# The fp16 high half of the feed-forward sums: cast on VectorE in every batch instead of on ScalarE

### What is the reference?

```python
def _expert_ffn(h, wi_w, wo_w, A, Bm):              # F = 1024, D = 256, R = 16
    inter = jnp.einsum('bsd,fd->bsf', h, wi_w)
    lora = jnp.einsum('bsr,fr->bsf', jnp.einsum('bsd,rd->bsr', h, A), Bm)
    inter = jax.nn.relu(inter + lora)
    return jnp.einsum('bsf,df->bsd', inter, wo_w)
...
h = _layernorm(x) * (1 + ca) + sa
x = x + ga * attention(h)                           # 16 heads of 64, 64 features
h = _layernorm(x) * (1 + cb) + sb
x = x + gb * (v0 * _expert_ffn(h, ..., A0, B0) + v1 * _expert_ffn(h, ..., A1, B1))
```

### What does the change do?

The flag `spare` is passed as true at every call in the code of ScalarE and of VectorE. In every batch ScalarE then leaves out its cast at L1044 and waits for the sum's semaphore before it overwrites the buffer of the first rectified product, and VectorE casts right after the sum, behind a wait for its own sum. In ScalarE's order a unit's cast came one unit later than VectorE's sum; on VectorE it comes directly behind that sum.

```diff
@@ ScalarE, iteration(), three calls
                     for back, u in units[0]:
-                        unit(i + 1 - back, u, spare=not att and back == 1)
+                        unit(i + 1 - back, u, spare=True)
...
```

### Where does the old version spend its time?

One profiled execution on the slowest core, in us unless ns is written; L12 is line 12 of the kernel. 1 busy time (PEld: TensorE's weight loads), 2 busy tenths in 40 slices (PEclk: granted clock), 3 DMA queues, 4 the chain that ended last, 5 costly groups with the idle time before them and its releaser, 6 DMA issues.

```text
span 1055.0 us, 18696 instructions
## 1 busy us (share of the span) xinstructions
PE 886.2 (84%) x6824; PEld 567.9 (54%) x6824; DVE 656.4 (62%) x1367; ACT 542.1 (51%) x877; POOL 487.5 (46%) x408
## 2 busy tenths in 40 slices
PE   4577988989988975987988988998988998998777
PEld 4233544545455452665566476475575575674544
DVE  3547355253543524578779769778777778787533
ACT  3444535354353435443865655845846747647422
POOL 3325234142341415435566475664664755755613
PEclk9798999999999986898999999999999999999899
DMA  6600000000000000010000000001001000001000
GB/s 240 183 2 20 2 21 1 20 20 0 20 0 0 1 1 1 1 36 32 1 2 31 27 0 30 25 0 41 14 2 52 0 30 25 0 30 25 1 25 21
DMA packets 11719, 25.83 MB, mean 24 GB/s; under 512 B 2050, under 2 KB 6154, under 8 KB 11682
## 3 DMA queue, kind: packets, MB, share of 16 engines
q1 hardware_dynamic: 11682, 25.34, 7.3%
HBM read 21.12 MB, written 4.22 MB: 24 GB/s over the span
## 4 chain that ended last, share of the span: by engine, by line
issue 25%; PE 24%; DVE 22%; POOL 14%; ACT 10%; DMA 1%; SPq 1%; POOLq 0%; DVEq 0%; ACTq 0%
POOL kexp L428 5%; PE bank L571 4%; PE bank L603 3%; POOL wkp_s L428 3%; PE bank L816 3%; POOL work L491 3%; PE bank L832 3%; DVE work L1404 2%; DVE stats L1152 2%; PE bank L625 2%; DVE qsum L1407 2%; PE bank L562 2%; PE bank L775 2%; ACT wkp_s L957 1%; POOL w L428 1%
## 5 line engine op out<-in xcount | busy, mean ns | idle before, releaser
L428 POOL TENSOR_TENSOR wkp_s<-sq_f,wkp_s 128x512 f16<-128x512 f32 x64 | 87.2, 1362 | 93.1 <-DVE wkp_s L1196 93.1
L428 POOL TENSOR_TENSOR w<-work,w 128x512 f16<-128x512 f32 x64 | 77.6, 1213 | 86.7 <-ACT w L1065 86.7
L1206 DVE TENSOR_REDUCE kdg<-sq_f 128x8 f32<-128x512 f32 x64 | 43.7, 683 | 109.3 <-ACT sq_f L966 109.1
L571 PE MATMUL bank<-wk_s,hT 128*128 128x512 f16 x384 | 96.6, 389 | 10.0 <-ACT sq_f L966 5.4
L603 PE MATMUL bank<-kexp,xhat 128*128 128x512 f16 x384 | 91.8, 390 | 11.0 <-POOL kexp L428 11.0
L562 PE MATMUL bank<-hT,wq_s 128*128 (+1 forms) x384 | 99.5, 398 | 0.0
L832 PE MATMUL bank<-featT,scores 128*128 128x256 f16 x768 | 87.7, 273 | 9.6 <-ACT scores L1069 8.9
L796 PE MATMUL bank<-xhat,wi_s 128*128 128x512 f16 x384 | 93.3, 379 | 2.4 <-DVE z_s L1513 1.4
L816 PE MATMUL bank<-wo_s,kexp 128*128 128x256 f16 x768 | 89.6, 275 | 5.9 <-DVE wk_s L1447 4.1
L571 PE MATMUL bank<-wkp_s,hT 128*128 128x512 f16 x384 | 94.5, 382 | 0.0
L428 POOL TENSOR_TENSOR kexp<-scores,kexp 128x1024 f16<-128x1024 f32 x32 | 68.0, 2142 | 52.1 <-issue 42.8
(11 more groups left out here) (166 smaller groups left out, 1844.4 us busy)
## 6 DMA issues: line engine op xcount, KB each, us to landing
x_in<-in_L_attn_x SPq DMA_DIRECT2D x16, 512.0 KB, 3.4
out_x<-xhat SPq DMA_DIRECT2D x8, 512.0 KB
row_a<-rows_scratch SPq DMA_DIRECT2D x8, 256.0 KB, 3.5
hT<-in_wmod SPq DMA_DIRECT2D x1, 1536.0 KB, 7.9
hT<-in_wk_t SPq DMA_DIRECT2D x1, 1024.0 KB, 9.2
featT<-in_L_attn_Wk SPq DMA_DIRECT2D x1, 1024.0 KB, 11.0
kexp<-in_L_attn_Wq SPq DMA_DIRECT2D x1, 1024.0 KB, 11.7
kexp<-in_wi_t SPq DMA_DIRECT2D x1, 1024.0 KB, 13.2
```

Source lines behind the costliest of these rows:

```text
L428: return pool.tensor_tensor(out, value, hi, ALU.subtract)
L571: op = pe.matmul(dst[:, :], hT[:, b, st, c, j * P:(j + 1) * P], w[:, mv, c, half * T:(half + 1) * T], start=(a == 0 and c == 0), stop=(a = ...
L1206: dve.tensor_reduce(kdg[s % 2][:, :], heads(sq_f[s % 2][:, :]), AX.X, ALU.add).then_inc(s_kdg, 1)
```

### What were the times without the change?

| what | value |
|---|---|
| median of 3 runs | 1054.25 us (1049.4 to 1059.76) |
| profiled execution | 1057.16 us, span 1055.0 us |
| TensorE matmul busy | 886.2 us, 84% of the span |
| VectorE busy | 656.4 us, 62% |
| ScalarE busy | 542.1 us, 51% |
| GpSimd busy | 487.5 us, 46% |
| GpSimd low halves of the feed-forward sums (L428, kexp<-wk_s) | 64, 76.6 us busy, mean 1202 ns |
| ScalarE copy of transposed weights (L1069) | 64, 66.1 us busy |

### What did the forecast say?

The prediction took VectorE and GpSimd taking turns to bound the middle step, at 9.7 us against 8.86. About 2 us more in each of seven batches, 12 us with some absorbed, gave 1066 us, range 1040 to 1086.

### What happened to the run time?

New time over old: 1.018, so slower.

The changed kernel took 1072.78 us (median of 4 runs, 1069.89 to 1075.41) against 1053.43 us before (median of 4, 1049.4 to 1059.76), a ratio of 1.018 with a 95% interval of 1.012 to 1.0235. On another chip, later, it was 1.0141 (1.01 to 1.0182). The change makes the kernel slower, by 1.8% on the first chip and 1.4% on the second.

What follows compares the result with a forecast made beforehand.

Steps and rivals of the forecast that it cites:

- ScalarE's relief: In the feed-forward loop, dropping a 0.638 us cast takes about 0.5 us per cast off ScalarE's part.
- Taking turns with GpSimd: In feed-forward steps, VectorE's cast waits for a running GpSimd operation: 0.84 us seen against 0.428 us, some 0.4 us wait.
- the middle step: Middle feed-forward step: 7.27 plus 1.28 plus 0.42 plus 0.7 us makes 9.7 us against 8.86, 0.8 us more.
- some absorbed: Over seven batches of about 2 us each, part of the added time vanishes, leaving 12 us in all.
- that still fits: Middle step: three undisturbed casts raise VectorE from 6.56 by 1.28 to 7.84 us, within the step's 8.86 us.
- The net figure: 0.5 us more in a middle step and its two neighbours, and 0.5 us where last casts precede output products.
- strongest case for the other side: ScalarE bounds the loop, casts fall into GpSimd's gaps: 24 us back, 1030 us; faster by over 1% had chance 0.2.

### Why was the prediction right?

**The cause.** The change is slower because VectorE's time paces the steps with feed-forward units, and a cast there holds VectorE for 0.81 us, of which 0.43 us are work and 0.38 us are waits for GpSimd. Two of these steps together took 16.33 us with no cast in either engine and 19.47 us with the cast on VectorE, 3.14 us more for 3.59 us more of VectorE's busy time. With a reduction of 0.42 us in the cast's place, on half of the columns, which no GpSimd operation stretches, the kernel was at 1.0047 of the kernel before (1.001 to 1.0084), beside 1.0141 (1.01 to 1.0182) for the changed kernel on the same chip. So about two thirds of the loss hang on the time above the undisturbed cast's.

**The sum, by iteration.** All times here are of iterations in which TensorE's clock was full throughout. The kernel before takes 73.65 us. With the cast in neither engine it is 72.59 us, 1.06 us less: that is ScalarE's relief. Eight reductions of 0.42 us in the cast's place, 3.36 us of VectorE time, bring it to 74.59 us, which is 2.00 us. Full-width reductions, 5.49 us, bring it to 75.66 us, 3.07 us. The changed kernel's casts, 6.50 us with their waits, bring it to 76.25 us, 3.66 us. In these three kernels the loop pays 56 to 60% of what VectorE is given, whether it is work or waiting (in two that made the high half ahead of the sum, from PSUM, it paid 29% of 3.80 us and 54% of 5.93 us). Plain work takes 0.94 us more than the relief gives, and the waits add 1.66 us: together the 2.60 us that the change costs.

**Taking turns with GpSimd.** The prediction said that the cast waits for a GpSimd operation already under way. It does: of the 56 added casts 45 took longer than 0.45 us, and each of these ended 0.28 or 0.29 us after a GpSimd operation; one took 1.44 us. The Trainium skill, in "SBUF — State Buffer", section "Who interferes with whom", says that the port pair that VectorE and GpSimd share is an exclusive lock, held for the whole instruction, and that casts in a two-port mode take it, operations with two SBUF inputs clash with GpSimd's reads, and reductions never do. The traces agree on all three: casts of up to 1.44 us against 0.43, a two-input operation of 1.67 against 0.68, and 56 reductions between 420 and 421 ns.

**The size of a step.** The prediction put the middle step at 9.7 us if all three casts took turns, as the sum of GpSimd's time and of the VectorE operations that take turns with it. The step took 9.95 us against 8.86. The figure is near, but the sum behind it is not what fills the step: with full-width reductions, which never took turns, the same step took 9.82 us, with GpSimd busy for 6.72 us and VectorE for 9.05 (6.81 and 9.03 in the changed kernel). What was then expected net was 0.5 us in each of three steps and 0.5 us in the step where the last casts precede the output products, 2 us a batch. The three steps grew by 0.9, 1.1 and 1.0 us, and the fourth became 0.3 us shorter: 2.6 us. Seven batches of 2 us would be 14 us, and "some absorbed" made them 12; the steps without units absorbed nothing, as their length at full clock is the same in both kernels.

**Where it missed.** The prediction put VectorE at 7.84 us of a step of 8.86 with three undisturbed casts added. The step that failed is its "that still fits": the 0.43 us of plain work were taken as free, with only the waits as a price. With a reduction of that length and no waits it cost 2.0 us an iteration. It was offset by a second misjudged term. ScalarE's relief was put at 0.5 us off the loop for each cast, and was 0.19 us (10.6 us in 56 casts, in the kernel with no cast at all; 0.13 us a cast in the loop at full clock). The net figure does not come out of its own terms either: 0.8 us more in a step, less 0.5 us for each of three casts, would be 0.7 us less, where 0.5 us more was forecast. So the direction and the waits were rightly seen, and that the size came near is in part luck. The forecast of 1066 us, 12 us more than the kernel before, is 6.8 us under the measured 1072.78 us, 19.4 us more. Its strongest case for the other side, in which ScalarE alone sets the time and its relief gives 24 us back, could not have come: removing the cast outright gives back only 10.6 us.

**What is left over.** The span is the time from a profiled execution's first instruction to its last. Of the 15.8 us between the two profiled spans, 7.2 lie in the five whole iterations, 2.3 in the two before them, 3.1 in the last one and its feed-forward input, and 1.2 ahead of the loop, where the code is the same. Five times 2.6 us would be 13.0. Less is seen because in three of the five the kernel before lost 1.7 us to the lower clock, and one step of the first took it 9.74 us instead of 8.86; the changed kernel had neither. The last 1.9 us lie in the last batch's feed-forward layer and after it, where the code is the same too. There TensorE's clock differs the other way. Windows over the 5 us before this layer and its first 3 us (the third column from the end is the clock), of the kernel before and of the changed one:

```profile
1015.09:1020.09 5.00, 2.79 (x6) 1.04 (x6) 0.69 (x2) 1.36 (x3) 0.65 (x1) 0.66 0.00 0
1020.09:1023.09 3.00, 2.26 (x11) 1.05 (x12) 2.07 (x3) 0.54 (x1) 0.00 (x0) 1.00 0.00 0
```

```profile
1028.96:1033.96 5.00, 2.80 (x6) 1.05 (x6) 0.69 (x1) 1.36 (x3) 0.66 (x1) 0.50 0.00 0
1033.96:1036.96 3.00, 2.26 (x6) 0.89 (x7) 2.08 (x3) 0.00 (x0) 0.00 (x0) 0.50 0.00 0
```

At 0.50, the lower of its two levels (1.2 GHz), TensorE got through 6 matmuls in 3 us, at 1.00 (2.4 GHz) through 11. TensorE had been equally busy in the 5 us before, 2.79 and 2.80 us. All six profiles with VectorE work added show 0.50 in those 3 us, the kernel before and the one without a cast 1.00. Why the clock rose later here, and why it fell in some of the loop's iterations, was not tried and stays open.

### What carries over to other kernels?

Before moving a cast, copy or other SBUF-to-SBUF operation to VectorE, look at what GpSimd does in that stretch: price the operation by its maximum in the trace beside GpSimd, not by its median where GpSimd is idle, and count VectorE's multiplications with two SBUF inputs as well. Then ask which engine's time paces the loop without the operation: if leaving it out altogether gives back only 1%, no other engine can do it at a profit unless that engine has real gaps. Leaving it out, and putting in an operation of the same length that cannot clash, are two cheap runs that part relief, work and waiting. Last, before reading a loop's pace as an average, look at the granted clock of each iteration: here the average showed 1.4 us where iterations at the same clock showed 2.6.

### What did the runs show of the hardware?

- VectorE's cast of 128x512 from fp32 to fp16 takes 0.43 us alone and up to 1.44 us beside GpSimd; the 45 stretched ones ended 0.28 or 0.29 us after a GpSimd operation. The wait is inside the record's duration, and no view shows it as idle time.
- A reduction over one element does the same cast in 0.686 us, with 686 to 687 ns in all 56, and so costs less on average than the faster form with its waits (0.81 us). It did not make the kernel measurably faster than the cast did: 1.0119 (1.0076 to 1.0162) against 1.0141 (1.01 to 1.0182).
- Of a GpSimd subtraction and a VectorE multiplication with two SBUF inputs that begin within 0.03 us of each other, one pays, and the recorded starts do not tell which: GpSimd took 1.71 us for 1.16 in the kernel before, VectorE 1.67 us for 0.68 with the half-width reduction, and GpSimd's start was the earlier one both times.
- A step of 82 matmuls, the same work each time, took 13.64 us at a granted clock of 1.00 and 15.33 us where the clock stood at 0.50 for some 3 us of it (mean 0.89). TensorE had been equally busy in the 10 us ahead, 7.27 and 7.28 us.
